# Attention kernel: SyncE issues its transfers in another order, Pool splits two projection weights at other steps

**Trace summary.** One profiled execution on the slowest core, in us unless ns is written; L12 is line 12 of the kernel. 1 busy time (PEld: TensorE's weight loads), 2 busy tenths in 40 slices (PEclk: granted clock), 3 DMA queues, 4 the chain that ended last, 5 costly groups with the idle time before them and its releaser, 6 DMA issues.

```text
span 1151.5 us, 15399 instructions; the slowest of 8 cores (1143.0 to 1151.5 us)
## 1 busy us (share of the span) xinstructions
PE 1020.1 (89%) x5048; PEld 786.1 (68%) x5048; DVE 763.3 (66%) x1825; ACT 571.2 (50%) x1175; POOL 408.6 (35%) x464
## 2 busy tenths in 40 slices
PE   2997999999899999999998986479998999999858
PEld 2765867777677677677676653258885888886647
DVE  6754877777777777778777699473476225736842
ACT  4514776676676667676666674481113001216710
POOL 2213645655645546636537122070032000013310
PEclk9988999999999899999999987699998999998979
DMA  7032152152342332432431440518202003215100
GB/s 239 19 83 71 52 121 76 56 118 75 81 97 70 87 90 71 112 88 58 125 77 51 98 108 28 191 42 293 74 1 73 1 1 117 84 46 114 58 1 36
DMA packets 39469, 94.45 MB, mean 82 GB/s; under 512 B 13502, under 2 KB 14558, under 8 KB 39390
## 3 DMA queue, kind: packets, MB, share of 16 engines
q1 hardware_dynamic: 39102, 92.43, 29.1%
q0 software_dynamic: 288, 1.05, 0.3%
HBM read 47.09 MB, written 10.44 MB: 50 GB/s over the span
## 4 chain that ended last, share of the span: by engine, by line
PE 62%; DVE 13%; SPq 6%; DMA 5%; ACT 4%; POOL 4%; issue 4%; ACTq 0%; DVEq 0%; POOLq 0%
PE banks L831 16%; PE banks L1874 14%; PE banks L713 6%; PE banks L647 4%; PE banks L582 4%; DMA qst<-m_row_lo 3%; PE banks L454 2%; PE banks L2108 2%; PE banks L2213 2%; PE banks L1864 2%; DVE prob L672 2%; POOL vt L1115 1%; DVE banks L609 1%; PE banks L2182 1%; ACT banks L656 1%
## 5 line engine op out<-in xcount | busy, mean ns | idle before, releaser
L656 ACT ACTIVATE banks<-banks 128x512 f32<-128x512 f32 (+3 forms) x384 | 184.0, 479 | 171.1 <-PE banks L647 167.7
L689 POOL TENSOR_SCALAR_AFFINE_SELECT prob<-prob 128x256 fp32r<-128x256 f32 x256 | 115.7, 453 | 332.7 <-DVE prob L672 332.7
L672 DVE TENSOR_TENSOR prob<-banks,prob 128x512 fp32r<-128x512 f32 (+3 forms) x384 | 210.6, 549 | 7.6 <-ACT prob L665 6.4
L713 PE MATMUL banks<-prob,vst 128*66 128x512 f32 (+3 forms) x768 | 205.3, 350 | 10.1 <-ACT y_out L728 5.6
L609 DVE CUSTOM_DVE_ANT_0 banks<-banks,mask_max 128x128 f32<-128x128 f32 (+3 forms) x256 | 126.4, 494 | 110.7 <-PE banks L582 110.4
L665 ACT CAST prob<-banks 128x512 fp32r<-128x512 f32 (+3 forms) x384 | 185.0, 482 | 8.5
L647 PE MATMUL banks<-qst,kst 98*128 98x512 f32 (+3 forms) x384 | 143.5, 374 | 47.9 <-DMA qst<-m_row_lo 35.5
L582 PE MATMUL banks<-kst,qst 96*128 96x512 f32 (+3 forms) x384 | 142.1, 371 | 6.7 <-DVE m_part L609 2.4
L713 PEld LDWEIGHTS banks<-prob,vst 128*66 128x66 f32 x768 | 102.6, 141 | 61.1 <-issue 8.8
L831 PE MATMUL banks<-xt_hi,wq_hi 128*128 128x512 f32 x336 | 136.1, 405 | 6.6 <-DVE vst L938 6.6
L831 PE MATMUL banks<-xt_hi,wq_lo 128*128 128x512 f32 x336 | 137.0, 408 | 0.0
(11 more groups left out here) (274 smaller groups left out, 1848.8 us busy)
## 6 DMA issues: line engine op xcount, KB each, us to landing
wq_raw<-w_qkv_dram SPq DMA_DIRECT2D x24, 512.0 KB, 4.0
X<-x_in_dram SPq DMA_DIRECT2D x8, 1024.0 KB, 9.5
qst<-srcq_hi SPq DMA_DIRECT2D x64, 128.0 KB, 2.3
kst<-srck_hi SPq DMA_DIRECT2D x64, 128.0 KB, 2.4
w_raw<-w_base_dram SPq DMA_DIRECT2D x12, 512.0 KB, 5.5
qst<-srcq_lo SPq DMA_DIRECT2D x32, 128.0 KB, 2.3
kst<-srck_lo SPq DMA_DIRECT2D x32, 128.0 KB, 2.4
y<-y_out SPq DMA_DIRECT2D x64, 64.0 KB, 2.0
```

The lines of the kernel that those rows point to most:

```text
L656: act.activation(scores, scores, ACT.Exp, scale=SCALE_A).then_inc(SA.exp_done, 1)
L672: dve.tensor_tensor(phl[1][:, u % HA.ring, 0:q1 - q0], main_bank(u)[:, 0:q1 - q0], raw(phl[0][:, u % HA.ring, 0:q1 - q0]), ALU.subtract).t ...
L689: pool.affine_select(out=diagonal, in_=raw(diagonal), compare_op=ALU.is_ge, fill=0.0, base=0, pattern=[[0, 2], [1, P]], channel_multiplier ...
L713: mm = pe.matmul(y_bank_a[:, q0 - half * HALF:q1 - half * HALF], vst[:, kt, value_slot(g, j), :], phl[s][:, u % HA.ring, 0:q1 - q0], start ...
```

**Starting point.**

| | before |
|---|---|
| time, median of 3 runs | 1154.44 us (1151.82 to 1155.08) |
| profiled execution: its own time / span of its slowest core | 1153.2 us / 1151.5 us |
| spans of the cores | 1143.0 to 1151.5 us |
| PE busy | 1020.1 us (89%) |
| DVE / ACT / POOL busy | 763.3 (66%) / 571.2 (50%) / 408.6 us (35%) |
| mean granted TensorE clock | 0.945 to 0.956 of full speed by core, 0.945 on the slowest |
| chain that ended last | PE 62%, DVE 13%, SPq 6%, DMA 5%, POOL 4% |
| of it, DMA qst<-m_row_lo | 3% |

**Computes.**

```python
qkv = einsum('btc,oc->bto', layernorm(x), w_attn); q, k, v = split(qkv)   # 32 heads of width 32
q, k = rope(q), rope(k)
attn = softmax(where(causal, q @ k.T / sqrt(32), -inf))
y = attn @ v
...
y = y + gating * softmax(q @ ak.T / sqrt(1024)) @ av      # adapter: 10 keys and values
x = x + einsum('btc,oc->bto', y, w_proj)
x = x + ffn(layernorm(x)); x = x + attention_b(layernorm(x)); x = x + ffn(layernorm(x))
```

**Change tried.** SyncE's program in a slot now has the rows of the maxima right behind the results, then the stacks, the weights, the denominators and the store, and the adapter's work last. Slots move: the projection weights are loaded in slots 21, 33 and 37 (before 9, 24 and 36), the stacks of the next group's heads 1 and 2 in 33 and 45 (before 28 and 40), the denominators in 8 (before 7), the store in 20 (before 19). Pool splits the second projection's weights in slots 38 to 40 (before 31 to 33) and the third's in 43 to 45 (before 42 to 44). In the last group the seven 512 KB loads of `y_sum`, which stood together in slot 20, ahead of that slot's rows, are issued one by one in slots 1, 9, 11, 13, 21, 23 and 25; the 24 small loads of `av`, before in slots 9, 13 and 16, two by two in twelve slots; and the four parts of the output projection's first weights, before all in slot 32, in slots 33, 34, 37 and 38. What is computed stays the same, and no instruction is added or taken away on the four compute engines. Pool masks the probabilities of the diagonal blocks before as after.

```diff
@@ -770,9 +770,9 @@
         ADAPTER_EARLY = (37, 38)
         ROPE_POOL_AT = ((2, 4, 9), (8, 10, 14), (15, 16, 19), (20, 22, 25))
         ADAPTER_ZERO, RESULT_ADD, RESULT = 6, 12, 17
-        WEIGHTS_POOL_AT = ((26, 27, 28), (31, 32, 33), (42, 43, 44))
-        WEIGHTS, STACKS = (9, 24, 36), (26, 28, 40, 3)
-        DENOMINATORS, STORE, ADAPTER_STORE = 7, 19, 41
+        WEIGHTS_POOL_AT = ((26, 27, 28), (38, 39, 40), (43, 44, 45))
+        WEIGHTS, STACKS = (21, 33, 37), (26, 33, 45, 3)
+        DENOMINATORS, STORE, ADAPTER_STORE = 8, 20, 41
         PROJECTION = 3 * CC
 
         def step_columns(k):
@@ -1226,28 +1226,28 @@
         def sp_a_group(sp, g, first, more):
 
             for k in range(HA.slots):
-                if not more:
-                    sp_adapter(sp, k)
-                if k in WEIGHTS and more >= 2:
-                    sp_a_weights(sp, g + 2, WEIGHTS.index(k))
                 if k == STACKS[3]:
                     sp_stack(sp, g, 3, first)
                 result = result_at(g, k - 1)
                 if result:
                     sp_y(sp, *result)
+                if (k + 4) % HA.n == 0 and ((k + 4) // HA.n < 4 or more):
+                    sp_max_rows(sp, g, (k + 4) // HA.n, last=not more)
+                if k in STACKS[:3] and more:
+                    sp_stack(sp, g + 1, STACKS.index(k))
+                if k in WEIGHTS and more >= 2:
+                    sp_a_weights(sp, g + 2, WEIGHTS.index(k))
                 if k == DENOMINATORS and not first:
                     sp_a_result_denominators(sp, g - 1)
                 if k == STORE and not first:
                     sp_a_result_store(sp, g - 1)
-                if k in STACKS[:3] and more:
-                    sp_stack(sp, g + 1, STACKS.index(k))
-                if (k + 4) % HA.n == 0 and ((k + 4) // HA.n < 4 or more):
-                    sp_max_rows(sp, g, (k + 4) // HA.n, last=not more)
                 if k in ADAPTER_EARLY and more == 1:
                     sp_adapter_scores(sp, ADAPTER_EARLY.index(k))
                 if k == ADAPTER_STORE and more:
                     sp_a_adapter_values(sp, g + 1)
                     sp_a_adapter_store(sp, g + 1)
+                if not more:
+                    sp_adapter(sp, k)
 
         def groups(eng, body):
 
@@ -1395,29 +1395,39 @@
             sp.dma_start(asc[0:CH_ROWS[c], c, :],
                          asc_dram[12 * AK * c:12 * AK * c + CH_ROWS[c], :]).then_inc(ad_in, 16)
 
+        ATTENDED_AT = (1, 9, 11, 13, 21, 23, 25)
+        PROJ_WEIGHTS_AT = (33, 34, 37, 38)
+        AV_AT = (9, 10, 11, 13, 14, 15, 17, 18, 21, 22, 23, 24)
+
         def sp_adapter(sp, k):
 
             if k == 0:
 
                 sp_adapter_scores(sp, AH - 1)
-            if k in (9, 13, 16):
+            if k in ATTENDED_AT:
+
+                g = ATTENDED_AT.index(k)
+                if g == 0:
+                    sp.wait_ge(yt_out, 16 * (G - 2))
+                elif g == G - 2:
+                    sp.wait_ge(yt_out, 16 * (G - 1))
+                sp.dma_start(y_sum[:, g, :], yt_dram[g]).then_inc(ad_yin, 16)
+            if k in AV_AT:
+
                 sp.wait_ge(av_zero, 1)
                 sp.wait_ge(av_out, 16 * G)
                 v = av_dram.rearrange("s k (g j d) -> k s g j d", g=G, d=HD)
-                g3 = (9, 13, 16).index(k)
-                for j in range(4):
-                    r0 = (4 * g3 + j) * AK
-                    for s in range(2):
-                        sp.dma_start(raw(av[r0:r0 + AK, s, g3::3, HD * j:HD * j + HD]),
-                                     v[:, s, g3::3, j, :]).then_inc(av_in, 16)
-            if k == 20:
-                sp.wait_ge(yt_out, 16 * (G - 1))
-                for g in range(G - 1):
-                    sp.dma_start(y_sum[:, g, :], yt_dram[g]).then_inc(ad_yin, 16)
-            if k == 32:
-
-                sp.wait_ge(rope_done, rope_count(G - 1, 3))
-                sp_dense_weights(sp, Dense("proj"), 0, first=True)
+                g3, j = divmod(AV_AT.index(k), 4)
+                r0 = (4 * g3 + j) * AK
+                for s in range(2):
+                    sp.dma_start(raw(av[r0:r0 + AK, s, g3::3, HD * j:HD * j + HD]),
+                                 v[:, s, g3::3, j, :]).then_inc(av_in, 16)
+            if k in PROJ_WEIGHTS_AT:
+
+                q = PROJ_WEIGHTS_AT.index(k)
+                if q == 0:
+                    sp.wait_ge(rope_done, rope_count(G - 1, 3))
+                sp_dense_weights(sp, Dense("proj"), 0, first=True, parts=(q,))
 
         def sp_adapter_last(sp):
 
@@ -1594,9 +1604,9 @@
 
         B_WEIGHTS_AT = (4, 5)
 
-        def sp_dense_weights(sp, d, o, first=False):
-
-            for q in range(d.parts):
+        def sp_dense_weights(sp, d, o, first=False, parts=range(4)):
+
+            for q in parts:
                 if not first:
                     sp.wait_ge(SD.w_lo, d.parts * (d.load_index(o) - 1) + q + 1)
                 sp.dma_start(d.chunks(q), d.dram[o, :, 2 * q:2 * q + 2, :]).then_inc(SD.w_in[q], 16)
```

**Effect.** Faster: a run takes 2.8% less time than it did.

| | before | changed |
|---|---|---|
| time, median of 4 runs | 1154.76 us (1151.82 to 1158.12) | 1122.17 us (1121.26 to 1123.32) |
| ratio of the times | | 0.9717, 95% interval 0.9689 to 0.9746 |
| profiled execution: span of its slowest core | 1151.5 us | 1119.6 us |
| spans of the cores | 1143.0 to 1151.5 us | 1110.7 to 1119.6 us |
| mean granted TensorE clock, slowest core | 0.945 | 0.957 |

A forecast was written before the change was run, and what follows sets the result against it. TensorE was taken to set the pace in the attention groups, so only its 35.5 us of waits for the maxima's rows could be won. Terms 14 + 8 = 22 us off 1154.4 gave 1132.4, stated as 1133 us, range 1124 to 1144.

The forecast's parts named there:

- the term of the middle groups: Six groups, slots 8 and 20: rows issued ahead of store and broadcasts win about 1.3 us each, 8 us in all.
- The last group: Rows of the maxima after Pool's multiply land near 719 us instead of 732.7, giving back some 14 us.
- Pool's weights at slots with fewer masks: Pool's weight work, moved to slots with fewer masks, was counted as nothing.
- The way to slower: First weights reach Pool late in slot 26; TensorE loses some 4 us in five groups, 1162 us; slower 0.03.

**Why the prediction was right in direction and too small.**

The measured gain is 32.6 us (1154.76 to 1122.17 us, ratio 0.9717); 22 us were forecast (1133 us, 1124 to 1144), and the time lies 2 us below that range. The step that failed is the term of the middle groups, 8 us: it priced one issue, 1.3 us in each of six groups, on the premise that the change can win only TensorE's waits. Measured, these groups gave about 20 us. By the mean of the eight cores, 19.4 us: 11.0 us in waits for these copies and 8.2 us in TensorE's busy time, whose clock hardly fell any more (2 stretches at half clock instead of 35). The main cause is that SyncE issues the copies of the row maxima earlier: ahead of the denominators' round trip through HBM and of the store in the middle groups, and ahead of the bunch of seven 512 KB loads in the last. TensorE's waits for these copies fell from 35.5 to 10.4 us. With the rows moved ahead in the middle groups alone, these groups reached the full gain (78.4 to 79.0 us at full clock, changed 78.3 to 78.8, against 80.4 to 82.7 before for groups 1 to 5) and the kernel took 1136 to 1138 us; with the last group changed alone it took 1135 to 1142 us; with the loads', stacks' and Pool's slots moved alone it stayed at 1152 to 1159 us.

**The last group, 14 us forecast: right in its size, with one loss overlooked.** The chain of waits showed the rows behind small loads, the store's landing and the seven large loads. From Pool's multiply to the rows' landing it went from 25.6 to 11.9 us on the slowest cores, 13.7 us less, and by the scores behind them 15.6 us less in the median of the cores. That the forecast's 14 lies so near the first is in part luck: it was read from core 6, whose longest wait, 16.6 us, was as short as any, where others had up to 21.0. The group gained 11.8 us, since its front grew by 3.9 us: a 320 KB load of the adapter now stands behind six stack transfers and three results, and TensorE waited 3.8 us for it, 1.8 us when it was put first again, and the group went from 88.1 to 86.4 us.

**The middle groups, 8 us forecast: this term was mis-sized; it is about 20 us.** Three things enter here.

- The price was set as one issue, the store's 1.31 us before slot 20's rows. Putting only the store back cost 0.4 to 0.9 us in a group at full clock, 4.3 us in six groups. That part was, if anything, forecast too high.
- Slot 8's rows were treated as nearly free: the four broadcasts ahead of them were named, but only the store's 1.3 us were put into the sum. Before the change these rows stood behind a store to HBM, its landing and four broadcasts, and left 17.2 to 18.5 us into the group where VectorE had them ready at 15.2. Now they leave at 15.2. Putting only the denominators back cost 0.9 to 1.7 us in a group at full clock, 6.6 us in six groups. TensorE's waits outside the long one, 18.9 us over the whole span, were a bound that held (11.0 us of them went); within it the waits for slot 8's and slot 20's rows follow each other in a group, so they add up.
- The clock was left out of the sum, with no reason given. In the trace before, the granted clock went to half for stretches of 3.4 us, 35 of them in groups 1 to 6 over eight cores; now there are 2. A group with one such stretch was 1.5 to 1.9 us longer: groups 1 to 4 took 81.7 to 82.7 us with one and 80.2 to 81.1 without. That is 33 stretches over 8 cores, 4.1 each, at some 1.7 us, or 7 us; TensorE's busy time in these groups fell by 8.2 us.

By the groups at full clock, before and changed (80.2, 80.5, 80.8, 81.1, 80.1, 78.5 against 78.4, 78.8, 78.7, 78.3, 78.4, 75.8 us; before, group 6 by one core alone), the waits themselves gave 12.8 us, and with the clock's 7 us that is 19.8, against 20.2 us measured by the sum of medians. Read directly from waits and busy time it is 11.0 and 8.2 us, so each part is known to within 1 or 2 us. On TensorE this is how one of the longest halts before slot 24 looked before the change, on core 6; columns are start us, us, engine, line, operation, and in brackets the idle time before it with what ended it:

```profile
303.06 0.50 PE L647 MATMUL banks<-qst,kst 98*128 98x512 f32 x1 [2.59 <-DMA qst<-m_row_lo]
303.40 0.40 PE L582 MATMUL banks<-kst,qst 96*128 96x512 f32 x1
...
306.01 0.63 PE L831 MATMUL banks<-xt_lo,wq_hi 128*128 128x512 f32 x1
```

and the same place in the changed kernel, on core 1:

```profile
293.47 0.50 PE L647 MATMUL banks<-qst,kst 98*128 98x512 f32 x1 [1.23 <-DMA qst<-m_row_lo]
293.81 0.39 PE L582 MATMUL banks<-kst,qst 96*128 96x512 f32 x1
...
295.56 0.41 PE L831 MATMUL banks<-xt_lo,wq_hi 128*128 128x512 f32 x1
```

After an idle 2.59 us the granted clock fell to 0.5, that is from 2.4 to 1.2 GHz, and a matmul of 512 columns in the records went from about 0.40 to 0.63 us; after 1.23 us it did not. Over the 48 groups (groups 1 to 6 on eight cores) the halt before slot 24 was 1.4 to 2.7 us long before the change, and 26 groups had a stretch at half clock; 30 of the 35 stretches began 42 to 47 us into the group, just behind that slot's first scores. In the changed kernel the halt was 0.7 to 1.5 us in 46 of the 48 groups, none of which had a stretch; the two that had one had the longest halts, 1.7 and 2.1 us. The length alone doesn't decide, though: before the change, on core 6, the halt was 1.5 us in group 1 and 1.6 us in group 4, and the clock fell in group 1 only. The Trainium skill's page "TensorE: Matmul & The Clock Gate", in Part 1 under "HAM oscillation", tells of a loop whose waits for a DMA bring the clock down to half rate in every round; the trace agrees in part, with a fall in 26 of the 48 groups before the change and about 1.7 us for each stretch.

**Pool's weights at slots with fewer masks, forecast as nothing: right.** With the slots of the loads, the stacks and Pool's splits moved alone the ratio was 0.9983 (0.9927 to 1.0038).

**The way to slower: it did not come.** It was that the first weights, loaded in slot 21 instead of 9, reach Pool late and TensorE loses some 4 us in each of five groups. But the middle groups took the same 78.4 to 79.0 us with the loads in slots 9, 24 and 36 as with them in 21, 33 and 37; on the slowest core of the changed kernel TensorE's matmuls waited for Pool's weights once, 0.9 us.

That the clock falls because of the halts is shown by putting one delay back with no other edit. With the store ahead of slot 20's rows again, the halt before slot 24 was back at 1.5 us (0.8 in the changed kernel, medians), and there were 21 stretches instead of 2, 18 of them just behind that halt. With the denominators ahead of slot 8's rows again, slot 24's halt stayed at 0.8 us and a shorter one before slot 12, 0.5 to 1.1 us in groups 1 to 5, came instead: there was 1 stretch in groups 1 to 5, and in group 6, where slot 12's halt was 1.3 to 2.2 us, four stretches began just behind it, on four of the five cores on which it was 1.7 us or more. Why one halt of 1.5 us is followed by a fall and another is not stays open.

**What to carry to other kernels.**

When a queue that issues in order feeds the busiest engine, count for every such transfer what stands ahead of it in the program, waits included, and add the delays of successive ones in a round. The total of the busiest engine's waits bounds what their removal gives, but not what the change gives: if TensorE is busy throughout, look in the trace for falls of the granted clock behind its halts, count them, and put them into the sum (here halts of 1.4 to 2.7 us, with a fall in half of the rounds, at 1.7 us each). When transfers are reordered, look at who comes last now: a 320 KB load behind others cost 3.8 us here.

**What the runs showed of the hardware.**

A granted clock of 0.81 appeared on six of eight cores (0, 1 and 4 to 7) in the profile of the kernel with the rows first in the middle groups alone, for 149 to 159 us in the first 265 us of the span; on cores 4 and 5 for 149 and 153 us with the store put back, and on cores 0 and 1 for 157 and 154 us with the denominators put back; and not at all in the profiles before and changed, where all eight cores ran the same dense matmuls at 1.00 in most middle groups. The same Part 1 of the Trainium skill's "TensorE: Matmul & The Clock Gate" gives 13/16 of 2.4 GHz as the state to expect of a die once three of its cores run dense matmuls; the level agrees (0.8125 in the records), but here it came to pairs of cores and not to whole dies, and only in some executions. The spans of one die's cores in the first of these profiles, with their mean clock:

```profile
core 0: 1144.4 us, clock 0.925
core 1: 1145.9 us, clock 0.931
core 2: 1124.7 us, clock 0.959
core 3: 1131.9 us, clock 0.953
```

Core 2, without it, is 20 us shorter than core 0 of the same die.
